# A batch-0 prologue cut into tiles and halves, and a last batch finished half by half

## The diff under test

The first block is gone; its work stands at the head of the attention block, where each engine starts as soon as its own data is there. The residual copy of batch 0 serves as the input of its first norm. The first two modulation vectors are computed before the rest; the other four, and their rows, come later (the rows between score units 1 and 2 of the first group). The evicted tiles of batch 0 have two sets of buffers in place of one. Batch 0's keys and queries of group 0 are made in halves of 512 tokens, and score units 0 and 1 start with the first half. The router's bias is added by VectorE and not by a matmul with one row. For batch 2 the second norm and router move from group 3 to group 1 of batch 3. For batch 3 the gated output weights, the modulation rows and the first half of the output projection stand inside the last group, and what follows goes by halves. The waits for the stores of h and of the output move from the end of the block to the first gather of the experts.

```diff
-        with nc.Block() as blk:      # the first block: loads, mod, w_t
...
+        w_nat = flat_p[:, 0:3 * KD * D].rearrange("p (w k c) -> p w k c", w=3, k=KD)
+        y_abs2 = flat_p[:, 1536:2304].rearrange("p (j d) -> p j d", d=HD)
+        c_sb, c_sig, g_row, g_row2 = (o_t[0:B, 0, i * D:(i + 1) * D] for i in range(4))
...
+        def y_of(b, t):
+            if b == 0 and t % 2:
+                return y_abs2, y_val2, y_one2[:, :, :]
+            return y_abs1[:, :, :], y_val1[:, :, :], y_one1[:, :, :]
...
+        def norm_group(b):
+            return 1 if b == LAST - 1 else 3
...
             @blk.tensor
-                pe.wait_ge(f_const, 1)
-                pe.wait_ge(f_ones, 1)
...
+                    if gi == 0 and u == 2:
+                        mod_as_rows()
+                        pe.wait_ge(f_kp, 2)
+                        pe.wait_ge(f_uq, 2)
...
-                def logits(b):
+                def logits(b, hs):
...
-                            pe.matmul(lo, o_t[:, k, t * P:(t + 1) * P], rw_sb[:, k, :], start=k == 0, stop=False)
-                        m = pe.matmul(lo, ones_f[0:1, :], rb_sb[:, :], start=False, stop=True)
+                            m = pe.matmul(lo, o_t[:, k, t * P:(t + 1) * P], rw_sb[:, k, :], start=k == 0, stop=k == KD - 1)
...
+                turn_c()
+                first_mod()
                 turn_x(0, 0)
-                for t in range(4):
+                turn_w(0)
+                turn_w(1)
+                project(0, 0)
+                turn_x(0, 1)
+                for t in range(1, NT):
                     project(0, t)
-                turn_x(0, 1)
-                for t in range(4, NT):
-                    project(0, t)
-                for kind in ("K0", "K1", "Q0", "Q1"):
-                    rows(kind, 0)
+                rows("K0", 0)
+                rows("Q0", 0)
+                other_mod()
+                pe.wait_ge(f_ones, 1)
                 zero_rank(0)
                 own_key(0)
+                rows("K1", 0)
+                rows("Q1", 0)
                 lost(0)
...
+                    if gi == GA - 1:
+                        project_o(b, 0)
                     if more:
                         lost(n)
                 pv(GA - 1, 7)
                 pv(GA - 1, 8)
-                weights_o(B - 1)
                 turn_back(GA - 1, 1)
-                spread_mod(B - 1)
-                turn_o(B - 1, 0)
-                turn_o(B - 1, 1)
-                project_o(B - 1, 0)
-                project_o(B - 1, 1)
-                turn_h(B - 1, 0)
-                turn_h(B - 1, 1)
-                logits(B - 1)
+                turn_o(LAST, 1)
+                turn_h(LAST, 0)
+                project_o(LAST, 1)
+                logits(LAST, (0,))
+                flags()
+                turn_h(LAST, 1)
+                logits(LAST, (1,))
...
             @blk.scalar
+                take_w(0)
+                take_w(1)
+                evict_y(0, 0)
+                for t in range(1, 7):
                     evict_y(0, t)
-                    count_kept(0, t)
-                stage(0)
+                    count_kept(0, t - 1)
+                stage_half(0)
+                evict_y(0, 7)
...
             @blk.vector
+                silu()
                 norm_stats(0, 0)
+                take_c()
                 normalize(0, 0)
+                take_first_mod()
                 modulate(0, 0)
                 norm_stats(0, 1)
                 normalize(0, 1)
-                for t in range(NT):
+                one_feature(0, 0)
+                modulate(0, 1)
+                one_feature(0, 1)
+                constants()
+                for t in range(2, 7):
                     one_feature(0, t)
-                key_counts(0)
-                keys(0)
-                queries(0)
+                first_half_keys()
+                one_feature(0, 7)
+                first_half_queries()
                 zero_rank(0)
                 losers(0)
                 negatives(0)
+                second_half_keys()
+                second_half_queries()
...
+                    if gi == 0:
+                        router_constants()
+                        feature_limits(0)
+                        finish_mod()
...
+                residual(LAST, 0)
+                last_center(0)
                 out_rows_of(GA - 1, 1)
+                last_norm(0)
+                good_rows()
+                residual(LAST, 1)
+                last_center(1)
+                router_max(LAST, (0,))
+                flag()
+                router_share(LAST, (0,))
+                last_norm(1)
+                router_max(LAST, (1,))
+                router_share(LAST, (1,))
...
             @blk.sync
-                sp.wait_ge(f_out, 16 * B)
-                sp.wait_ge(f_hout, 16 * B)
+                sp.wait_ge(s_tab, 16)
...
+                pool.wait_ge(f_hout, 16 * (B + 1))
                 for e in range(4):
                     gather(e)
```

More of the change, by code:

```diff
@@ L224, in build_kernel @@
-        pro.close()
+        rb_sb = sba("rb_sb", [P, E])
+        s_const, s_cload, s_mload, s_wload = sem("s_const"), sem("s_cload"), sem("s_mload"), [sem(f"s_wload{i}") for i in range(3)]
+        s_ld, s_tab, s_mload2 = sem("s_ld"), sem("s_tab"), sem("s_mload2")
         x_v = x.rearrange("b (n p) d -> b p n d", p=P)
@@ L361, in p_of, with h_of, halves, tiles_of @@
             return p_buf[:, (NU * gi + u) % PB]
+        def y_of(b, t):
+            if b == 0 and t % 2:
+                return y_abs2, y_val2, y_one2[:, :, :]
+            return y_abs1[:, :, :], y_val1[:, :, :], y_one1[:, :, :]
+        def h_of(b, half):
+            return h_t2 if b == 0 and half else h_t[:, :, :]
+        LAST = B - 1
+        def norm_group(b):
+            return 1 if b == LAST - 1 else 3
+        def halves(b):
+            return ((0,), (1,)) if b == LAST else ((0, 1),)
+        def tiles_of(hs):
+            return range(4 * hs[0], 4 * hs[-1] + 4)
+        def y_turn(b, t):
+            i = NT * b + t
+            return i if b else i - 1
+        def staged(kind, n):
+            if n == 0:
+                return 1 + (kind[0] == "Q") + 2 * int(kind[1])
+            return 2 * n + 3 + (kind[0] == "Q")
         with nc.Block() as blk:
@@ L380, in m_drained, with turn_c, mod_cols, first_mod @@
                     pe.wait_ge(f_mfree, m_at[k] + 1)
+                def turn_c():
+                    m_begin(("C",))
+                    pe.wait_ge(s_const, 1)
+                    pe.wait_ge(f_csig, 1)
+                    for k in range(KD):
+                        m = pe.transpose(ps[:, 7, k * B:(k + 1) * B], c_sig[:, k * P:(k + 1) * P], ident[0:B, 0:B])
+                    m.then_inc(f_mfull, 1)
+                def mod_cols(o, lo, hi):
+                    for m6 in range(lo * KD, hi * KD):
+                        for k in range(KD):
+                            m = pe.matmul(o[:, (m6 - lo * KD) * B:(m6 - lo * KD + 1) * B], wmod_sb[:, k, m6 * P:(m6 + 1) * P],
+                                          c_t[:, k, :], start=k == 0, stop=k == KD - 1)
+                    return m
+                def first_mod():
+                    m_begin(("M01",))
+                    pe.wait_ge(s_mload, 16)
+                    pe.wait_ge(f_ct, 1)
+                    mod_cols(ps[:, 7, :], 0, 2).then_inc(f_mfull, 1)
+                def other_mod():
+                    u = ("MT",)
+                    begin(u)
+                    pe.wait_ge(s_mload2, 16)
+                    mod_cols(buf(u)[:, 0, :], 2, 6).then_inc(full_of(u)[0], 1)
+                def mod_as_rows():
+                    u = ("MR",)
+                    begin(u)
+                    for bank, lo, n in ((0, 3 * D, 2 * D), (1, 5 * D, D)):
+                        for k in range(KD):
+                            m = pe.matmul(buf(u)[0:B, bank, 0:n], c_t[:, k, :], wmod_sb[:, k, lo:lo + n],
+                                          start=k == 0, stop=k == KD - 1)
+                    m.then_inc(full_of(u)[0], 1)
+                def turn_w(i):
+                    u = ("WT", i)
+                    begin(u)
+                    for w in ((0, 1), (2,))[i]:
+                        pe.wait_ge(s_wload[w], 16)
+                        for k in range(KD):
+                            for h in range(KD):
+                                m = pe.transpose(buf(u)[:, w % 2, k * D + h * P:k * D + (h + 1) * P],
+                                                 w_nat[:, w, h, k * P:(k + 1) * P], ident[:, :])
+                    m.then_inc(full_of(u)[0], 1)
                 def turn_x(b, half):
@@ L394, in project @@
                     pe.wait_ge(f_hT, 2 * b + t // 4 + 1)
+                    src = h_of(b, t // 4)
                     for bank, lo, n in ((0, 0, 2 * D), (1, 2 * D, D)):
+                        if b == 0 and t == 0:
+                            pe.wait_ge(f_wt, 2 + bank)
                         for k in range(KD):
```

(155 more changed lines are left out.)

474 lines of the change are left out of this document (224 added, 250 removed).

## The program it belongs to

```python
mod = (silu(c) @ wmod).reshape(4, 6, 1, -1)
sa, ca, ga, sb, cb, gb = (mod[:, i] for i in range(6))
ga, gb = ((2 * (g >= 0) - 1) * maximum(abs(g), 0.25) for g in (ga, gb))
h = layernorm(x) * (1 + ca) + sa
x = x + ga * attention(h, wq, wk, wv, wo)   # one feature of 16 kept per head in q, k, v; causal; 64 keys kept per query
h = layernorm(x) * (1 + cb) + sb
# router: scores = softmax(h @ router_w + router_b); each expert takes its 512 best tokens of all 4096
# expert: relu(tok @ w1 + b1) @ w2 + b2, times the score, scatter-added over the tokens
x = x + gb * experts(h)
```

## The kernel as it stood

| what | value |
|---|---|
| time, median of 3 | 1168.53 us (1168.46 to 1172.29) |
| profiled execution, its own time | 1168.28 us |
| its span | 1166.5 us |
| TensorE busy | 978.1 us (84%) |
| VectorE busy | 652.7 us (56%) |
| ScalarE busy | 506.7 us (43%) |
| granted TensorE clock, mean of the span | 0.905 of full |

### One profiled run, no edit

One profiled execution on the slowest core, in us unless ns is written; L12 is line 12 of the kernel. 1 busy time (PEld: TensorE's weight loads), 2 busy tenths in 40 slices (PEclk: granted clock), 3 DMA queues, 4 the chain that ended last, 5 costly groups with the idle time before them and its releaser, 6 DMA issues. The chain is left out here.

```text
span 1166.5 us, 19195 instructions
## 1 busy us (share of the span) xinstructions
PE 978.1 (84%) x7592; PEld 545.0 (47%) x7592; DVE 652.7 (56%) x1378; ACT 506.7 (43%) x680; POOL 186.3 (16%) x280
## 2 busy tenths in 40 slices
PE   6453899999999999899998999998501799999996
PEld 4222344444444445454445453446401476666664
DVE  2445657756657764759666556643367555554441
ACT  0043666777466774556675646660000111111120
POOL 1231003200012200013110000000000434334322
PEclk9675999999899998999999899997555799999998
DMA  2200000000010001010000210002271244342211
GB/s 91 73 18 1 1 19 20 1 2 1 1 55 19 1 1 41 34 55 2 1 2 1 74 37 1 2 1 75 72 278 68 57 105 109 106 109 40 24 15 22
DMA packets 35456, 47.75 MB, mean 41 GB/s; under 512 B 2010, under 2 KB 31778, under 8 KB 35234
## 3 DMA queue, kind: packets, MB, share of 16 engines
q1 hardware_dynamic: 29218, 37.93, 9.7%
q0 software_dynamic: 6144, 8.52, 4.4%
HBM read 33.73 MB, written 12.72 MB: 40 GB/s over the span
## 5 line engine op out<-in xcount | busy, mean ns | idle before, releaser
L850 ACT ACTIVATE p_buf<-ps 128x1024 f32<-128x1024 f32 x288 | 279.2, 1023 | 188.3 <-PE ps L460 124.0
L451 PE MATMUL ps<-qx,kd 32*128 32x512 f32 (+3 forms) x1280 | 146.3, 527 | 23.6 <-DVE p_buf L1068 19.8
L482 PE MATMUL ps<-p_buf,vv 128*17 128x512 f32 (+3 forms) x1664 | 157.0, 479 | 0.0
L1824 ACT ACTIVATE h_t<-ps,b_t 128x512 f32<-128x512 f32 x64 | 44.0, 687 | 244.3 <-PE ps L1764 244.3
L1068 DVE SCALAR_TENSOR_TENSOR p_buf<-ps,p_buf 128x1024 f32<-128x1024 f32 x64 | 76.1, 1221 | 81.6 <-ACT p_buf L850 75.5
L1764 PE MATMUL ps<-tok_t,w_sb 128*128 128x512 f32 x256 | 114.1, 604 | 0.0
L1774 PE MATMUL ps<-w_sb,h_t 128*128 128x256 f32 x512 | 112.5, 380 | 0.8 <-ACT h_t L1824 0.8
L1774 PEld LDWEIGHTS ps<-w_sb,h_t 128*128 128x128 f32 x512 | 96.6, 190 | 15.3 <-ACT h_t L1824 1.6
L397 PE MATMUL ps<-w_t,h_t 128*128 128x512 f32 (+1 forms) x256 | 93.7, 514 | 8.8 <-DVEq L986 8.6
L451 PEld LDWEIGHTS ps<-qx,kd 32*128 32x128 f32 x1280 | 52.5, 189 | 64.5 <-issue 47.4
L1764 PEld LDWEIGHTS ps<-tok_t,w_sb 128*128 128x128 f32 x256 | 49.2, 194 | 59.2 <-issue 58.9
(11 more groups left out here) (249 smaller groups left out, 1444.9 us busy)
## 6 DMA issues: line engine op xcount, KB each, us to landing
w_sb<-in_L_ffn_w_dram SPq DMA_DIRECT2D x16, 1024.0 KB, 8.6
h_table<-xr SPq DMA_DIRECT2D x4, 1056.0 KB, 4.6
x_in<-in_L_attn_x_dram SPq DMA_DIRECT2D x8, 512.0 KB, 3.5
xr<-in_L_attn_x_dram SPq DMA_DIRECT2D x4, 1024.0 KB, 5.5
out_dram<-xr SPq DMA_DIRECT2D x4, 1024.0 KB, 4.8
wmod_sb<-in_L_wmod_dram SPq DMA_DIRECT2D x1, 1536.0 KB
b_sb<-in_L_ffn_b_dram SPq DMA_DIRECT2D x1, 1024.0 KB, 9.5
gb_sb<-gb_table SPq DMA_DIRECT2D x1, 512.0 KB, 10.2
```

Source lines behind the costliest of these rows:

```text
L451: pe.matmul(o, key, qx[r, par, t0:t0 + w], start=True, stop=False)
L482: m = pe.matmul(ps[32 * h:32 * h + HD + 1, 6, o:o + w], vv[:, (gi // NG) % 2, i, HG * (gi % NG) + h, :], p_of(gi, u)[:, h, lo:lo + w], sta ...
L850: act.activation(p_of(gi, u)[:, 2 * a:2 * a + 2, :], buf(w), ACT.Exp, scale=0.25).then_inc(free_of(w)[0], 1)
L1824: act.activation(h1_t[:, f, :], ps[:, L1_BANKS[f % 3], :], ACT.Relu, bias=b1_t[:, e * FO + f:e * FO + f + 1]).then_inc(s_h1, 1)
```

## On the chip

Change in run time: -5.8%.

The changed kernel took 1100.30 us (median; 1100.23 to 1104.49) against 1168.49 us before (1168.14 to 1172.29): 68.2 us less, ratio 0.9418, 95% interval 0.9389 to 0.9448. The profiled execution took 1100.29 us, its span is 1098.6 us. The forecast was 1105 us, between 1093 and 1119.

The account below looks back on a forecast made before the run. The prediction took both ends of attention as chains of waits with no engine full, and groups and experts as bound by TensorE. Front 46, end 14 and bias matmuls 3 made 63 us less: 1105 us, between 1093 and 1119.

Parts of the forecast that it names:

- the front: Before the first scores: 50 us less from earlier start, tile pace and halves, 4 given back, net 46.
- the end: Last turned output to fourth block, 51.3 us before: 20 less; net 14 after the last group's lengthening.
- 30 us here, first eviction at 21: Start of attention: x loaded at once brings the first tile's eviction from 51.3 to about 21 us.
- Tile pace: Batch 0's eight projected tiles: two buffer sets give about 2.8 us a tile, 17 us less in all.
- The 5.4: Microseconds per projected tile in the kernel before, from eight tiles taking 43 us.
- 3 for the halves: Front: making rows and keys by halves hides perhaps 3 of 20.6 us.
- bias matmuls gone from three other batches: 3: Router logits of the three batches other than the last: dropping the bias matmuls saves 3 us.
- the 0.59 that the forecast itself takes for the end: Logits at the end: microseconds a tile for the bias matmuls that go away.
- The last group gets longer by 6: Last group: the half projection, ahead of the last value matmuls, and its weights add 6 us.
- 6.0 us pass to the fourth block and not 5: After the last shares: entering the fourth block was counted at 5 us.

## Afterwards

### Why the prediction was right, and which step failed

The measured change is 1168.49 to 1100.30 us, 68.2 less, where 63 less was forecast. The range held it, and the mechanism at both ends was right; one term, for the bias matmuls, was far too small, and others were off and partly cancelled. In the traces of the two kernels the front gained 46.3 us (46 forecast), the groups from 1 to 12 gained 10.4 (3 forecast), the last batch's groups lost 5.5 (6 forecast) and the end gained 17.2 (20 forecast); 0.5 was given back in the fourth block.

The main cause is the start. Before, weights, all modulation vectors and a barrier came ahead of the first load of x, at 32.9 us; now x is loaded at 1.2 us and the first projected tile is evicted at 19.8 us, not 51.3. With the serial first block alone put back, the kernel took 1127.2 us and kept 42.4 of the 68.2 us: the block is worth about 26 us. The forecast (30 us here, first eviction at 21) had the mechanism right and the size nearly. With the block put back the first eviction comes at 48.3 us and not at 51.3: VectorE starts the first norm at 36.4 us there and started it at 38.4 before, as it made constants ahead of it, which in the changed order it makes after the second tile.

Tile pace: the forecast took 2.8 us a tile with two sets of buffers in place of 5.4, and 17 us for it. The traces show 2.5 us a tile in the undisturbed stretch; with one set put back 4.9 us a tile, the first scores 11.7 us later, and 1113.5 us in all, so about 12 us. The mechanism was right, the size too large. The 5.4, read from the kernel before, was a mean over a first interval of 8.7 us, in which VectorE normalized the second half of x, and a steady pace of 4.9; a second set of buffers acts on the steady pace, and part of that waiting was hidden behind constants on VectorE. From the first eviction to the first scores 63.6 us became 44.4, 19.3 less, where 17 for the pace and 3 for the halves were forecast: the sum came out, but as 11.7 for the second set and 7.6 for the halves and the new order together, which no run separates. The whole front was forecast at 46 net and is 46.3 once group 0 is done (50.8 at the first scores, 4.5 given back in group 0). That it fits so closely is in part luck.

The bias: before, the router's bias was added by one small matmul for each tile; now VectorE adds it. The step that failed is "bias matmuls gone from three other batches: 3". It is wrong in two ways. Eight tiles at the 0.32 us of a bias matmul at the full clock make 2.6 us a batch and 7.7 for three; at the 0.59 that the forecast itself takes for the end they make 14. And these matmuls, 8 columns wide, stand in a run during which the clock falls from full to half: with the bias put back the eight tiles' run in group 7 took 10.0 us, without it 3.8. With the bias alone put back on TensorE the kernel took 1119.3 us, 18 us lost over all four batches. That is more than its removal gave: in the kernel before the clock fell later in these runs, and they took 8.2, 8.4 and 8.1 us in the three groups with a norm, where with the bias put back they took 10.0, 9.8 and 10.1. So about 5 of the 18 us are an earlier fall of the clock, and an estimate from these rows, one execution each, is 13 us for the bias, about as much as the second set of buffers. The groups from 1 to 12 had 10.4 us of gain where I forecast 3 (4.9 and 2.5 where a norm stands, about 3 with the clock alone in a group whose work is unchanged; the last is luck).

The norm of batch 2: the second norm and router of that batch moved from the last group, 15, to group 13. The forecast gave this move to a light group no term, and the balance is indeed near zero: group 13 got 10.4 us longer, and with the norm alone put back in the last group that group is 9.0 longer and the chain behind it 2.5. About 1 us; the times (1103.2 against 1100.3) don't resolve it. "The last group gets longer by 6" therefore did not come out as such: it got 4.9 us shorter, since the norm left it when the half projection came in.

The end: 51.7 us from the first matmul that turns the last output back (799.38 before, 748.18 now) to the fourth block became 34.5, so 17.2 less, where 20 were forecast. Putting the half projection alone behind the last group made the group 6.7 shorter and the chain 12.3 longer (1104.5 us), so the forecast's 6 for the group was about right. From the last shares 6.0 us pass to the fourth block and not 5; with the wait for the last stores put back 8.1 us pass, so that wait is worth 2.1.

One by one the six parts lose 25.8, 18.1, 12.0, 3.1, 2.1 and 1.7 us, 62.8 of 68.2; the last three are no larger than the scatter of the times and rest on the traces. The rest was not isolated: halved keys in group 0 and halved norm and logits at the end were not tried alone, and each of these numbers carries 2 to 3 us of scatter between executions. Nor need the parts add up, as the bias shows.

### What to carry to other kernels

Before tuning a kernel's steady part, look at what its first load waits for: a serial block of weights, modulation vectors and a barrier ahead of the main input cost 26 us here, while TensorE was busy 8 to 9 tenths of every slice of the groups. Cost a group of tiny matmuls by its whole length in a trace and not by their count, as the clock may fall within it, and move what another engine can add in a quarter of a microsecond off TensorE. What putting a part back costs is not always what its removal gave: here 18 us against some 13. Work moved from one full group to another is worth its difference in waits only, here 1 of 10 us; work moved from a lone chain into a group that keeps the clock high is worth more (12.3 us there against 6.7 here).

### What the runs showed of the hardware

The granted TensorE clock fell to half while TensorE had nearly no idle time: in the kernel with the bias matmuls back it was busy 2.57 of 2.60 us at a granted clock of 1.00 and then 7.43 of 7.60 us at 0.50 (1.2 in place of 2.4 GHz), all of it with matmuls of 8 columns behind weight loads of 128. In the changed kernel the same logits without the bias ended just as the clock fell, and the work behind them paid instead (0.55 over the next 7.1 us). In the kernel before it fell 4.9 us into the same logits. A full busy share is thus no sign that the clock holds. What brings the fall is open: TensorE had waited 1.65 us for ScalarE up to 4.4 us before the logits with the bias back, and no run separates such a wait from the small matmuls.

The same code kept or lost the clock from one trace to the next. In group 4 TensorE waited 2.55 us for VectorE's mask before and 2.54 us after. Before, the following eight score matmuls took 2.09 us at the low clock, after, 1.14 us at the full one, and the group 49.0 against 45.9 us. With the norm of batch 2 put back in a later group, which changes nothing up to here, they took 2.09 us again. The three, in this order:

```profile
296.55 2.09 PE L451 MATMUL ps<-qx,kd 32*128 32x512 f32 x8 [2.55 <-DVE p_buf L1068]
```

```profile
250.23 1.14 PE L415 MATMUL ps<-qx,kd 32*128 32x512 f32 x8 [2.54 <-DVE p_buf L1234]
```

```profile
253.07 2.09 PE L415 MATMUL ps<-qx,kd 32*128 32x512 f32 x8 [2.54 <-DVE p_buf L1234]
```

The times of the changed kernel follow its mean granted clock: 1100.23 us at 0.929, 1104.49 us at 0.921. The Trainium skill's page "TensorE: Matmul & The Clock Gate" says in the section on the HAM clock gate that the monitor runs free of the kernel, so that the place of a change differs from run to run; this scatter agrees with it.
